# Attention tiles of two sequences in turns, with the last products moved behind the experts

### What does this kernel compute?

```
xn  = layernorm(x)
k, q, v = xn @ Wk.T + bk, xn @ Wq.T + bq, xn @ Wv.T + bv
attn = softmax(causal(q @ k.T * 128**-0.5)) @ v          # per sequence
gate = top2(softmax(xn @ Wr + br))                       # two of 16 experts for each row
y_e  = relu(xn @ W1[e] + b1[e]) @ W2[e] + b2[e]
out  = x + attn + sum over the two experts of gate_e * y_e
```

### What does the change do?

- The attention tiles are worked off in the order 0, 1, 8, 9, 2, 10, 3, 11, 4, 12, 5, 13, 6, 14, 7, 15, so that the spans are 1, 2, 1, 2, 3, 3, 4, 4, 5, 5, 6, 6, 7, 7, 8, 8.
- All value products of the first 14 go to bank `pO[0]`, each after the one before it was read; `pO[1]` holds the small jobs.
- The value products of the last two tiles, the transposes of the gates (`dense`) and the four bias products with their additions move behind the expert tiles, in place of 22 repeated identity products (`KEEP`).
- The scales of the weights come in two batches of eight experts, not four of four; two `low` parts fewer are made before the expert tiles.
- `pairs_dram` is laid out by partition, so that a load of two row tiles reads 2 KB in one piece for each partition.
- The last sums, additions and sends are cut into halves of two row tiles.

```diff
-    NSUM = 3
-    KEEP = 22
+    SUM_TILES = [(0, 4), (4, 8), (8, 10), (10, 12)]
+    NDIAG = SUM_TILES[-1][1]
+    LAST = 2
+    SG = 8
...
-        pairs_v = pairs_dram.rearrange("(t p k) d -> p t k d", p=P, k=K)
+        pairs_v = pairs_dram.rearrange("(p t k) d -> p t k d", t=NT, k=K)
...
+        ORDER = [b * TB + i for i in range(TB) for b in range(B)]
+        ORDER = [0, 1] + [a for a in ORDER if a not in (0, 1)]
+        SPAN = [a % TB + 1 for a in ORDER]
         def groups_until(t):
-            return sum(-(-(u % TB + 1) // G) for u in range(t))
+            return sum(-(-SPAN[u] // G) for u in range(t))
+        def seconds_until(t):
+            return sum(SPAN[u] > G for u in range(t))
...
-        SUMS = {1: 0, 3: 1, 6: 2, 10: 3}
-        BIAS = {9: 0, 11: 1, 12: 2, 14: 3}
-        HIGH = {4: (0,), 6: (1,), 8: (2,), 10: (3,), 12: (4,), 13: (5,)}
-        LOW = {5: (0,), 7: (1,), 9: (2,), 11: (3,), 13: (4,), 14: (5,)}
+        SUMS = {2: 0, 10: 1}
+        HIGH = {4: (0,), 5: (1,), 6: (2,), 7: (3,), 11: (4,), 12: (5,)}
+        LOW = {6: (0,), 11: (1,), 12: (2,), 13: (3,)}
         HIGH_LATE = {j: (j + 6,) for j in range(E - 6)}
-        LOW_LATE = {j: (j + 5,) for j in range(1, E - 5)}
+        LOW_LATE = {j: (j + 3,) for j in range(1, E - 3)}
+        def bank_of(t):
+            return pO[0] if t < NT - LAST else pO[(TILES - NT + t) % 2]
...
-            for n, (a, z) in enumerate(((12, 14), (0, 4), (14, 16), (4, 8), (8, 12))):
+            for n, (a, z) in enumerate(((12, 14), (0, 4), (14, 16), (4, 8), (8, 10), (10, 12))):
...
-                nc.scalar.copy(denseT[:, :], pO[0][:, :]).then_inc(denseT_copied, 1)
+                nc.scalar.copy(denseT[:, :], pT[0][:, :]).then_inc(denseT_copied, 1)
...
+            softmax(0)
+            softmax(1)
+            probsT_copy(0)
+            for t in range(NT - 1):
+                if t + 2 < NT:
+                    softmax(t + 2)
+                probsT_copy(t + 1)
+                for e in SQUARES.get(t, ()):
+                    squares(e)
+                for e in HIGH.get(t, ()):
+                    high(e)
+                if t == 3:
+                    exponentials()
...
+                if j == E:
+                    act.wait_ge(gates_done, 1)
+                if E <= j < E + K * NDIAG:
                     k, t = (j - E) % K, (j - E) // K
                     nc.scalar.activation(diag[k][:, t, :], ident[:, :], ACT.Copy,
                                          scale=gate[:, k, t:t + 1]).then_inc(diag_done, 1)
+            denseT_copy()
...
-            def add_bias(t, g, bank):
+            def add_bias(g, bank):
                 dve.wait_ge(b2_done, g + 1)
                 here = slice(G * g, G * g + G)
-                dve.wait_ge(o_read, t)
+                dve.wait_ge(o_read, NT)
                 dve.tensor_tensor(xin[:, here, :], bank[:, :].rearrange("p (t d) -> p t d", t=G), xin[:, here, :],
                                   ALU.add).then_inc(b2_added, 1)
-                dve.wait_ge(b2_added, g + 1)
...
-                s = slice(WG * g, WG * g + WG)
+                s = slice(SG * g, SG * g + SG)
...
-                dve.scalar_tensor_tensor(out=xin[:, t, :], in0=pO[t % 2][:, 0:D], scalar=rinv[:, t:t + 1],
-                                         in1=xin[:, t, :], op0=ALU.mult, op1=ALU.add).then_inc(o_read, 1)
...
+                a = ORDER[t]
+                dve.scalar_tensor_tensor(out=xin[:, a, :], in0=bank_of(t)[:, 0:D], scalar=rinv[:, t:t + 1],
+                                         in1=xin[:, a, :], op0=ALU.mult, op1=ALU.add).then_inc(o_read, 1)
+            row_max(0)
+            row_max(1)
+            probsT_copy(0)
+            row_max(2)
+            for t in range(NT - 1):
+                if t >= 1:
+                    inverse_sum(t - 1)
+                    attended(t - 1)
+                probsT_copy(t + 1)
+                if t + 3 < NT:
+                    row_max(t + 3)
+                if t == 0:
+                    rank(NG - 1)
+                if t == 1:
+                    tiles_of_experts()
+                if t in SUMS:
+                    scales(SUMS[t], pO[1])
+                if t == 3:
+                    experts_of_tiles()
+                if t == 4:
+                    first_rows()
+                if t == 5:
+                    rows_of_tiles()
+                if t == 6:
+                    bias_table()
+                if t == 7:
+                    gates()
+                if t == 11:
+                    dve.wait_ge(scale_done, E // SG)
+                    factors()
+                if t == 12:
+                    factor_tables()
+                for e in LOW.get(t, ()):
+                    low(e)
+            for t in range(NT - LAST, NT):
+                inverse_sum(t)
...
-                here = slice(G * n, G * n + G)
+                a, z = SUM_TILES[n]
                 dve.wait_ge(sum_done, n + 1)
-                dve.tensor_tensor(xin[:, here, :], pA(n).rearrange("p (t d) -> p t d", t=G), xin[:, here, :],
-                                  ALU.add).then_inc(res_done, 1)
+                dve.tensor_tensor(xin[:, a:z, :], pA(n)[:, 0:(z - a) * D].rearrange("p (t d) -> p t d", d=D),
+                                  xin[:, a:z, :], ALU.add).then_inc(res_done, 1)
+            attended(NT - 2)
+            attended(NT - 1)
+            for g, bank in enumerate((pT[1], pA(3), pT[0], pT[1])):
+                add_bias(g, bank)
+            dve.wait_ge(b2_added, NG)
             combine(6)
             add_sums(0)
             combine(7)
             add_sums(1)
             add_sums(2)
+            add_sums(3)
...
-            def dense_transposes(bank):
+            def dense_transposes():
                 pe.wait_ge(gates_done, 1)
+                pe.wait_ge(xs_lo, TILES)
                 for g in range(NG):
-                    ins = pe.transpose(bank[:, g * P:(g + 1) * P],
+                    ins = pe.transpose(pT[0][:, g * P:(g + 1) * P],
                                        dense[:, G * g:G * g + G, :].rearrange("p t e -> p (t e)"), ident[:, :])
                 ins.then_inc(denseT_done, 1)
             def bias_products(g, bank):
-                pe.wait_ge(b2_in, 16 * 2 * G)
-                pe.wait_ge(denseT_copied, 1)
...
+                q, at = ORDER[t] * P, ORDER[t] // TB * S
...
-                i = t % TB
+                i, first = SPAN[t] - 1, ORDER[t] // TB * TB
                 pe.wait_ge(pt_act, t + 1)
                 if i + 1 > G:
-                    pe.wait_ge(pt_dve, sum(u % TB + 1 > G for u in range(t + 1)))
-                if t >= 2:
-                    pe.wait_ge(o_read, t - 1)
-                if t == 0:
+                    pe.wait_ge(pt_dve, seconds_until(t + 1))
+                if t >= NT - LAST:
+                    pe.wait_ge(y_done, TILES - NT + t + 1)
+                elif t >= 1:
+                    pe.wait_ge(o_read, t)
+                else:
                     pe.wait_ge(slotrow_done, 2)
                     pe.wait_ge(lg_copied, NG)
                     pe.wait_ge(v_copied, NG)
-                if t == 1:
-                    pe.wait_ge(total_read, 1)
-                if t == 5:
-                    pe.wait_ge(onehot_done, 1)
-                if t == 6:
-                    pe.wait_ge(b1_read, 1)
-                if t == 8:
-                    pe.wait_ge(denseT_copied, 1)
-                if t == 14:
-                    pe.wait_ge(cf_done, 1)
-                if t - 1 in SUMS:
-                    pe.wait_ge(scale_done, SUMS[t - 1] + 1)
-                if t - 1 in BIAS:
-                    pe.wait_ge(b2_added, BIAS[t - 1] + 1)
                 for j in range(i + 1):
-                    ins = pe.matmul(pO[t % 2][:, 0:D], probsT[t % 2][:, j // G, j % G * P:(j % G + 1) * P],
-                                    v[:, t // TB * TB + j, :], start=(j == 0), stop=(j == i))
+                    ins = pe.matmul(bank_of(t)[:, 0:D], probsT[t % 2][:, j // G, j % G * P:(j % G + 1) * P],
+                                    v[:, first + j, :], start=(j == 0), stop=(j == i))
                 ins.then_inc(o_done, 1)
-            def carry(t, bank):
-                if t and (t in SUMS or t in BIAS or t in (4, 5, 7, 13)):
-                    pe.wait_ge(o_read, t)
+            def carry(t):
+                bank = pO[1]
                 if t == 0:
                     ranks(NG - 1)
-                if t == 4:
+                if t == 2:
+                    pe.wait_ge(total_read, 1)
+                    weight_sums(0, bank)
+                if t == 5:
+                    pe.wait_ge(scale_done, 1)
                     tile_rows(bank)
-                if t == 5:
+                if t == 6:
+                    pe.wait_ge(erow_done, 1)
+                    pe.wait_ge(onehot_done, 1)
                     hidden_biases(bank)
-                if t == 7:
-                    dense_transposes(bank)
-                if t == 13:
+                if t == 10:
```

(123 more changed lines are left out.)

10 lines of the change are left out of this document (removed).

### What does the profiler show before the change?

One profiled execution on the slowest core, in us unless ns is written; L12 is line 12 of the kernel. 1 busy time (PEld: TensorE's weight loads), 2 busy tenths in 40 slices (PEclk: granted clock), 3 DMA queues, 4 the chain that ended last, 5 costly groups with the idle time before them and its releaser, 6 DMA issues.

```text
span 197.8 us, 4998 instructions
## 1 busy us (share of the span) xinstructions
PE 172.0 (87%) x1528; PEld 150.7 (76%) x1528; DVE 114.6 (58%) x445; ACT 117.0 (59%) x347; POOL 104.1 (53%) x150
## 2 busy tenths in 40 slices
PE   6899968968886999878999999999999899869483
PEld 6777544734775665667999999999999899868382
DVE  2868781999569287756888755444455445310071
ACT  3685986445843753610999867886897784620000
POOL 7735888888888880000155555554555455454000
PEclk9999995799999999999999999999999999999978
DMA  5799994111253102563544101001000100000883
GB/s 148 200 350 405 404 409 179 42 40 45 82 160 85 43 28 67 109 131 83 113 104 112 38 16 43 30 10 43 36 22 27 39 17 34 27 17 0 258 269 110
DMA packets 23441, 21.62 MB, mean 109 GB/s; under 512 B 3589, under 2 KB 18259, under 8 KB 23416
## 3 DMA queue, kind: packets, MB, share of 16 engines
q1 hardware_dynamic: 20888, 17.06, 28.4%
q0 software_dynamic: 2528, 4.24, 6.2%
HBM read 14.94 MB, written 7.32 MB: 113 GB/s over the span
## 4 chain that ended last, share of the span: by engine, by line
PE 64%; DVE 16%; issue 6%; POOL 4%; DMA 4%; ACT 3%; another core or an unknown queue 1%; SPq 1%; POOLq 0%; DVEq 0%
PE pO L1148 21%; PE pS L1136 5%; PE pS L1138 5%; PE pO L1047 5%; PE pS L1137 5%; PE pS L1003 3%; PE pS L1180 3%; PE pS L914 3%; DMA slots<-pairs_dram 3%; DVE pS L742 2%; PE pT L1104 2%; PE pO L982 2%; PE pT L1016 2%; DVE xin L761 2%; PE pO L888 2%
## 5 line engine op out<-in xcount | busy, mean ns | idle before, releaser
L421 POOL DMA_INDIRECT pairs_dram<-ybuf,pair x47 | 46.2, 984 | 60.3 <-DVE ybuf L824 48.5
L551 ACT ACTIVATE xT<-pS,b1t 128x128 f32<-128x128 f32 x188 | 54.6, 409 | 24.0 <-PE pS L1138 23.5
L1148 PE MATMUL pO<-w,xT 128*128 x376 | 52.0, 282 | 1.5 <-DVE ybuf L824 1.5
L1148 PEld LDWEIGHTS pO<-w,xT 128*128 128x128 f32 x376 | 45.6, 192 | 1.7 <-issue 1.7
L413 POOL DMA_INDIRECT slots_dram<-rows,slotrow x32 | 31.4, 981 | 13.5 <-POOL tick L415 8.3
L1136 PE MATMUL pS<-xT,w1hi 128*128 128x128 f16 x188 | 34.0, 219 | 2.3 <-DVE xT L817 1.4
L1138 PE MATMUL pS<-xT,w 128*128 128x128 f16 x188 | 33.9, 219 | 0.0
L1137 PE MATMUL pS<-xT,w1hi 128*128 128x128 f16 x188 | 33.9, 219 | 0.0
L816 DVE CAST xT<-pT 128x128 f16<-128x128 f32 x47 | 13.7, 291 | 31.4 <-PE pT L1104 28.1
L1136 PEld LDWEIGHTS pS<-xT,w1hi 128*128 x188 | 21.3, 113 | 3.6 <-DVE xT L817 2.1
L1137 PEld LDWEIGHTS pS<-xT,w1hi 128*128 x188 | 21.4, 114 | 0.0
(11 more groups left out here) (158 smaller groups left out, 274.4 us busy)
## 6 DMA issues: line engine op xcount, KB each, us to landing
w<-in_L_ffn_W SPq DMA_DIRECT2D x8, 1024.0 KB, 8.3
slots<-slots_dram SPq DMA_DIRECT2D x47, 65.0 KB, 1.9
slots<-pairs_dram SPq DMA_DIRECT2D x8, 256.0 KB, 5.3
slots_dram<-slots SPq DMA_DIRECT2D x16, 65.0 KB
xin<-in_L_attn_x SPq DMA_DIRECT2D x4, 256.0 KB, 3.6
out<-xin SPq DMA_DIRECT2D x3, 256.0 KB, 2.3
pairs_dram<-ybuf,pair POOLq DMA_INDIRECT x47
slots_dram<-rows,slotrow POOLq DMA_INDIRECT x32
```

Of the source, the lines that this page charges most:

```text
L421: pool.indirect_dma_start(pairs_dram, bass.IndirectOffsetOnAxis(ap=pair[:, j:j + 1], axis=0), ybuf[:, j % NYB, :], None, bounds_check=NT * ...
L551: ins = nc.scalar.activation(hid[:, j % NHB, here], pA(j)[:, here], ACT.Relu, bias=b1t[:, c, j:j + 1])
L1148: ins = pe.matmul(pO[r % 2][:, 0:D], hid[:, r % NHB, c * P:(c + 1) * P], second_weights(r, c), start=(c == 0), stop=(c == NCH - 1))
```

### How fast was the old version?

| what | value |
|---|---|
| median of three runs | 200.26 us |
| the profiled execution: its time, its span | 199.78 us, 197.8 us |
| TensorE busy | 172.0 us (87%) |
| VectorE busy | 114.6 us (58%) |
| ScalarE busy | 117.0 us (59%) |
| GpSimd busy | 104.1 us (53%) |
| attention | 30.6 to 92.5 us |
| expert tiles | 92.5 to 177.5 us, some 1.73 us each |
| tail: pairs written, read, summed, sent | 177.5 to 197.8 us |
| largest traffic of the weight loads, by slice of 4.9 us (page, part two) | 405, 404, 409 GB/s |
| traffic while the pairs come in (slices 38 and 39) | 258, 269 GB/s |

### Did it help?

Change in run time: -6.2%.

The changed kernel took 186.75 us, the median of ten runs (185.42 to 187.22), beside 199.66 us for the kernel before (ten runs, 197.77 to 201.96): a ratio of 0.9381, with a 95% interval of 0.9341 to 0.9421. The profiled execution of the changed kernel took 188.38 us and has a span of 186.6 us. Executions of one kernel fall into faster and slower ones, the slower mostly at a lower granted TensorE clock, and the profiled executions of three kernels here are slow ones: the changed kernel, the one with pairs in 1 KB and the one with all late work and the tile order back.

A forecast was written before the change was run, and what follows sets the result against it. TensorE was taken to bound the attention's second half, VectorE its first part. From 200.3 us, 8 us in the attention and 2 us in the tail gave 190 us, range 186 to 195.5.

The forecast's parts named there:

- 7.5 us from work taken out of it: Attention: four bias products (4.4 us) and two tiles' value products (4.3 of 19.5 us) leave; 7.5 us counted, as rows overlap.
- 0.5 us from fewer waits: Attention: 0.5 us more gained from fewer waits, though each value product waits until the one before it was read.
- nothing from the order of the tiles: Attention: the order itself was given no gain.
- the 0.6 us that were forecast for these: End of the expert tiles: dense transposes ahead of the last result cost some 0.6 us.
- The single bank as the way to 205 us: Attention: most of 14 value products wait 1 us for VectorE, deferred additions delay the end 3 us; slower had chance 0.04.
- The fear that the short tiles pile up where VectorE is full: First part of the attention: the short tiles now all fall where VectorE is busy 13.69 of 15.0 us; no size.
- The late products did fit behind the last result: Tail: about 7.5 us of products fit before the first pairs are there, near 185 us, with little to spare.
- The forecast 2 us: Tail: some 2 us together from faster loads of pairs and a last addition half as wide.
- loads in pieces of 2 KB: Tail: one piece of 2 KB per partition instead of two of 1 KB lands 2.1 MB some 2 us sooner.

### Why the time was right and its reasons were half wrong

190 us in a range of 186 to 195.5 was forecast, and 186.75 came. The stages moved about as said (attention -9.8 for -8, tail -2.5 for -2). The causes are others, and that the attention came out near is in part luck, as two errors cancel. Forecast for it were 7.5 us from work taken out of it, 0.5 us from fewer waits and nothing from the order of the tiles. By the traces the work gave 5.1 us (55.9 us with it and 50.8 us without, both in the old order of the tiles), the shorter waits, with the small changes that go along with them, 6.1 us (62.0 to 55.9), and the new order of the tiles took 1.4 us back.

**The main cause.** TensorE waited in the attention for VectorE to read value products, and the new issue order and the split banks take most of that away. Such waits were 6.6 us in sum in the kernel before. With all late work (the last two tiles' value products, gate transposes and bias products) and the order of the tiles put back, TensorE was as busy in the attention as before (52.3 against 52.8 us), but waited 2.3 us for such reads and was idle for 3.6 us instead of 9.2, and the experts began at 86.5 us instead of 92.6. The spans of these two profiled executions are 190.6 and 197.8 us: 7.2 of the 11.2 us that the whole change gave. In time that kernel took 186.74 us at a granted clock of 0.991, and the kernel before 194.74 us at 0.988 on the same chip; the medians of 187.53 and 199.71 us lie further apart, as the kernel before ran at 0.957 to 0.974 in its other executions there. The new issue order alone brought the kernel before to 194.2 us (ratio 0.9738), the split banks alone to 195.57 us (0.9862), beside 199.6 us. Before the change VectorE took a row maximum of up to 1.22 us and a copy before it read a product's bank, and the next small job needed that bank. The Trainium skill, in "PSUM — Partial Sum Buffer" (Engine vs sequencer instructions), says of the queues of ScalarE, VectorE and GpSimd that they "are strict FIFO". The timeline agrees: in the kernel before a job at 49.66 us stood behind a row maximum that began at 47.86.

**"0.5 us more as gained from fewer waits and nothing for the order itself."** The 0.5 us failed. "Order" was that of the tiles; the order in which VectorE issues has no term, though the trace of before had 6.6 us of waits for its reads, six rows with one releaser. Shorter waits were worth some 6 us of the attention.

**"7.5 us" of TensorE work taken out.** The work left: busy time fell from 52.8 to 44.0 us. But what it was worth was mis-sized. Late work put back in full lengthened the attention by 5.1 to 5.4 us, and in time cost 3.4 us (190.12 against 186.75), or 2.5 us with the old order of tiles (187.53 against 185.07, on two chips). Put back in halves it cost nothing for the value products (186.58) and about 1 us for the gate transposes and biases (187.52). Part of the work that left turned into idle time of TensorE: 8.2 us, against 5.5 to 6.2 us with one half back. Beside that the same scores and transposes took 30.6 us in the changed kernel, at a granted clock of 0.93 in the attention, and 28.7 us at 0.97 in the one with the value products back. Whether the missing work lowers the clock there is open, since with the gate transposes and biases back it was 0.94.

**What the moved work gave back.** The experts took 86.3 us, against 84.1 with the value products back, and that kernel has the gate transposes before the last result too; so it is not the 0.6 us that were forecast for these. In the changed kernel TensorE was idle for 0.87 and 1.75 us just before the first expert product. The two stretches from the first expert product on, of the changed kernel and then of the one with the value products back (length, busy time and number of instructions by engine, granted clock, DMA share, GB/s):

```profile
82.80:85.90 3.10, 3.10 (x28) 2.97 (x29) 0.58 (x2) 1.60 (x5) 0.00 (x0) 0.50 0.46 103
```

```profile
82.50:85.60 3.10, 3.09 (x44) 2.91 (x45) 2.45 (x11) 2.15 (x8) 0.00 (x0) 1.00 0.48 107
```

At a granted clock of 0.50, the lower level of 1.2 GHz, 28 products went through where the other kernel passed 44. Half of 3.1 us, 1.55 us by estimate, is most of the 2.2 us between the two stages. Two more kernels with all late work behind the experts began them at a granted clock of 0.50 and 0.58 and took 85.7 and 85.9 us for them; with either set or both back it was 1.00 and 84.1 to 84.3 us. The Trainium skill, in "TensorE: Matmul & The Clock Gate" (Wait — 56ns, not 53.3ns?), has matmuls of 128 columns start every 106.7 ns at the lower clock and every 55.6 ns at the higher. The timeline of the changed kernel agrees, with starts at 82.83, 82.93 and 83.04 us in that stretch and at 87.52, 87.57 and 87.63 later.

**The single bank as the way to 205 us.** The feared way to a slower kernel was that most of 14 value products wait 1 us each for VectorE, as they now share a bank. They did wait, but 3.2 us in sum and not 14 us, since VectorE now reads each product ahead of its row maximum; with the old issue order and the split banks the sum was 4.3 us. Before, the small jobs had waited 6.6 us at the two banks.

**The turns.** Taking the tiles of the two sequences in turns was given nothing, and cost a little: in the old order of tiles the changed kernel took 185.07 us, a ratio to before of 0.9322 against 0.9381 with overlapping intervals, and its experts began 1.4 us sooner. With all late work back in the attention the turns cost 2.6 us, 190.12 against 187.53 us on one chip. The fear that the short tiles pile up where VectorE is full agrees with the traces: from 34 to 46 us, with VectorE busy for some 11 of the 12 us either way, TensorE was idle for 4.0 us in the changed kernel and for 1.2 us with the old order.

**The tail.** The late products did fit behind the last result: they ended near 176.0 us, and the first sum, at 176.67, waited for its pairs. The forecast 2 us came in the two traces (20.0 to 17.5 us), but not from loads in pieces of 2 KB: in pieces of 1 KB the kernel took 186.02 us, and its tail was 18.0 us. The Trainium skill, in "DMA: Bandwidth & Descriptors" (Specifications), puts the least transfer for line rate at 512 B. That 1 KB and 2 KB, both above it, came out alike agrees. Nearly half of the 2.5 us belongs to the one execution of the kernel before: its last sums ran at half pace after two idle stretches of 2.3 and 1.9 us, and in two other kernels with the old tail unchanged (the new issue order alone, the split banks alone) the half pace fell on the first sums and the tail took 18.9 and 18.8 us. So the change to the tail is worth some 1.4 us by the traces. The last addition, half as wide (0.42 us for 0.69), and the smaller send behind it (2.27 us to the end for 2.73) make up 0.7 us of that; the halves were not tried by themselves. Whether more work on TensorE ahead of the sums shortens the tail is open: 30 identity products for 22, which only keep TensorE busy, went with full clock in the trace and with 199.24 beside 199.71 us.

**Left open.** The new issue order is ScalarE's and VectorE's at once, and the two were not parted. The two batches of scales for four, the two `low` parts fewer and the new places of the small jobs were not tried by themselves; issue order and banks give 5.4 us of the attention's 6.1 if the two simply add up, which was not tried either. Executions of the kernel before spread from 194.7 to 201.8 us on one chip, and the late work's share is known to about a microsecond.

### What carries over to other kernels?

Before counting what work leaves the busiest engine, add up its waits by releaser: several small rows with one releaser are a queue on another engine, and the remedy is to have that engine issue the freeing read ahead of its long operations. Moving work away from an engine that the others already make wait turns part of it into idle time, and a short idle stretch in front of a dense stage can be paid again in clock. Test parts of a change together as well as alone: two halves that cost nothing and about 1 us by themselves cost 3.4 us together. And hold a stage of one trace against the same stage in other kernels that leave it unchanged: nearly half of the tail's gain belonged to one execution.

### What was not expected of the hardware?

TensorE lost its full clock after short gaps, 0.87 and 1.75 us with two transposes between them, and then ran 3.1 us at 0.50. And the loads of pairs came no faster in pieces of 2 KB: they moved up to 309 GB/s in a slice of the page, beside 406 GB/s for the weights, but with the kernel back at 1 KB the time did not rise, and in the kernel before with the new issue order alone, which loads pieces of 1 KB, a slice reached 342 GB/s.
